# Edge steps in pairs of one block: a tile-ordered ring for gathered rows, two steps per PSUM sum, all scaling on GpSimd

**Profiler page.** How to read it: one execution, slowest core, us unless ns; L and a number is a source line. 1 busy time by engine, 2 the same in 40 slices (tenths; PEclk the granted TensorE clock), 3 DMA queues, 4 the chain that set the end, 5 groups by cost and what they waited for, 6 DMA issues and landing times. The chain is left out here.

```text
span 6983.4 us, 90989 instructions
## 1 busy us (share of the span) xinstructions
PE 4231.5 (61%) x19460; PEld 3407.4 (49%) x19461; DVE 2709.3 (39%) x5930; ACT 733.5 (11%) x1539; POOL 3083.8 (44%) x3149
## 2 busy tenths in 40 slices
PE   4688888888267665299434444444444444567991
PEld 3577777777155544177323333333334333444660
DVE  4222322322887765144333333333233333441005
ACT  0122222222000001022100000000000000011110
POOL 1166666665044432400446666662666666111004
PEclk8878888888699986699656655555555555558995
DMA  6444444544155533212321111111111111011113
GB/s 220 115 156 155 156 156 155 159 156 146 38 173 180 175 121 116 80 63 64 92 62 27 28 27 28 27 28 27 27 28 28 28 28 28 10 40 49 67 59 77
DMA packets 413373, 594.05 MB, mean 85 GB/s; under 512 B 95618, under 2 KB 319906, under 8 KB 411319
## 3 DMA queue, kind: packets, MB, share of 16 engines
q1 hardware_dynamic: 291467, 348.01, 14.9%
q0 software_dynamic: 104768, 200.65, 11.3%
q10 hardware_dynamic: 17052, 44.41, 1.7%
HBM read 390.13 MB, written 207.04 MB: 86 GB/s over the span
## 5 line engine op out<-in xcount | busy, mean ns | idle before, releaser
L1830 POOL DMA_INDIRECT big<-t_d,src_tiles x1564 | 1507.5, 964 | 948.4 <-issue 427.3
L2053 PE MATMUL v_bank<-big,v_oh 128*128 x3328 | 698.3, 384 | 1359.5 <-DVE big L1908 703.8
L2053 PEld LDWEIGHTS v_bank<-big,v_oh 128*128 128x128 f32 x3328 | 645.0, 290 | 1459.1 <-issue 1457.8
L639 POOL DMA_INDIRECT se_xj<-xl_d,se_idx x832 | 843.6, 1014 | 371.4 <-issue 240.8
L1908 DVE TENSOR_TENSOR big<-big,v_bank 128x64 f32 x1664 | 367.9, 221 | 1525.9 <-issue 1396.6
L736 PE MATMUL se_z_ps<-big,se_oht 128*128 x1664 | 582.1, 482 | 125.8 <-issue 102.7
L1010 PE MATMUL ae_bank<-ae_v,ae_oh 128*128 128x266 f32 x1664 | 446.8, 426 | 219.9 <-DVE big L994 182.9
L682 DVE TENSOR_TENSOR se_z<-se_z_ps,se_xj 128x528 f32<-128x528 f32 x416 | 290.0, 705 | 601.6 <-PE se_z_ps L736 360.7
L965 POOL TENSOR_TENSOR ae_v<-ae_v,ex 128x1536 f32<-128x1536 f32 x104 | 297.5, 2860 | 497.9 <-DMA ae_v<-xj_d 497.9
L758 PEld LDWEIGHTS se_al_ps<-atta,se_zt 128*128 128x128 f32 x3328 | 494.2, 227 | 25.9 <-issue 25.6
L1010 PEld LDWEIGHTS ae_bank<-ae_v,ae_oh 128*128 128x128 f32 x1664 | 337.7, 208 | 328.9 <-DVE big L994 214.2
(11 more groups left out here) (398 smaller groups left out, 5745.6 us busy)
## 6 DMA issues: line engine op xcount, KB each, us to landing
xj_d<-se_xj SPq DMA_DIRECT2D x208, 528.0 KB
ae_v<-xj_d SPq DMA_DIRECT2D x208, 528.0 KB
big<-t_d,src_tiles POOLq DMA_INDIRECT x1564
buf_d<-ex ACTq DMA_DIRECT2D x10, 2048.0 KB
e_xs<-buf_d SPq DMA_DIRECT2D x106, 128.0 KB
y_d<-e_y SPq DMA_DIRECT2D x106, 128.0 KB
se_xj<-xl_d,se_idx POOLq DMA_INDIRECT x832
v_xt<-xnt_d SPq DMA_DIRECT2D x98, 128.0 KB
```

The source lines that it names most:

```text
L639: nc.gpsimd.indirect_dma_start(half_of(u)[:, k, :], None, table, bass.IndirectOffsetOnAxis(ap=idx[:, u, k:k + 1], axis=0)).then_inc(landed ...
L1830: nc.gpsimd.indirect_dma_start(rows[:, t % RING, :], None, table, bass.IndirectOffsetOnAxis(ap=m.srct[:, t:t + 1], axis=0)).then_inc(lande ...
L2053: last = nc.tensor.matmul(bank[u][:, k * MH:(k + 1) * MH], oh[:, u, k, :], of_block(rows, at[k]), start=True, stop=True)
```

**Old kernel.**

| what | before |
|---|---|
| median of 3 runs | 6988.58 us (6986.56 to 6995.08) |
| the profiled execution | 6985.13 us, its span 6983.4 us |
| TensorE matmul, busy | 4231.5 us (61%) |
| GpSimd, busy | 3083.8 us (44%) |
| VectorE, busy | 2709.3 us (39%) |
| ScalarE, busy | 733.5 us (11%) |

**Task.**

```python
def _L0_gnn_ref(x, edge_index, edge_attr, W_l, b_l, W_r, b_r, att, bias):
    x_l = (x @ W_l + b_l).reshape(n, H, C)          # H = 8, C = 32
    x_r = (x @ W_r + b_r).reshape(n, H, C)
    src, dst = (edge_index[0], edge_index[1])
    x_j = x_l[src]
    g = jax.nn.leaky_relu(x_r[dst] + x_j, NEG_SLOPE)
    alpha = jnp.einsum('ehc,hc->eh', g, att) + jnp.log(edge_attr)[:, None]
    amax = jax.ops.segment_max(alpha, dst, num_segments=n)
    ex = jnp.exp(alpha - amax[dst])
    denom = jax.ops.segment_sum(ex, dst, num_segments=n)
    out = jax.ops.segment_sum(x_j * (ex / (denom[dst] + 1e-16))[..., None], dst, num_segments=n)
    return out.reshape(n, H * C) + bias

def gcn_conv(x, W, b, src, dst, n_nodes):            # called twice, 64 features
    h = x @ W
    ...
    agg = jax.ops.segment_sum(h[src] * norm[:, None], dst, num_segments=n_nodes)
    return agg + h * (dinv * dinv)[:, None] + b
```

**Patch.** Steps of a block now come in pairs ("windows"); a block with an odd number gets a step that no edge belongs to. That makes 880 steps in 110 groups, or 440 windows, each of one block. `edge_steps` works out the new tables (tile, slot and block, the tiles that a group needs, the windows that must be done before a tile group of 4 is free). The gathered rows are held in a ring of 6 groups of 4 tiles, in the score stage and in the convolutions (there 96 tiles before). SyncE waits for each tile group to land, counts it in, and frees the group two before it when its last window has been used. The score stage gathers each tile once (782 gathers instead of 832) and stores by tile. The aggregation loads each step's tile by an address from a table, scales all eight steps on GpSimd, sums two steps in one PSUM bank, and adds per window into one accumulator. In the convolutions the loads of the attention's rows move from SyncE to ScalarE's queue.

```diff
-NG = (NT + NB - 1 + GS - 1) // GS
+NG = (NT + 2 * NB - 1 + GS - 1) // GS
+NW = NS // 2
+WG = GS // 2
-RING = 96
+RG = 6
+RING = RG * GT          # GT = 4
 # score_edges, GpSimd
-                def gather(h, u, r):
-                    if at_least(h, 4):
-                        pool.wait_ge(landed[u], 16 * HS * r)
-                        pool.wait_ge(s["z_ready"], 2 * h - 6)
-                        pool.wait_ge(stored[u], 16 * r)
...
+                for tg in range(NTG):
+                    if tg >= RG:
+                        pool.wait_ge(s["free"], tg - RG + 1)
+                    for t in range(tg * GT, min((tg + 1) * GT, NT)):
+                        nc.gpsimd.indirect_dma_start(xj[:, t % RING, :], None, table,
+                                                     bass.IndirectOffsetOnAxis(ap=m.srct[:, t:t + 1], axis=0)).then_inc(landed[tg % RG], 16)
 # score_edges, SyncE
+                    sp.wait_ge(landed[u], 16 * (GT * (tg // RG) + hi - lo))
+                    sp.sem_inc(s["tiles_in"], 1)
+                    sp.dma_start(m.xj_d[lo:hi].rearrange("t p d -> p t d"), xj[:, lo % RING:lo % RING + hi - lo, :]).then_inc(stored[u], 16)
+                    if 2 <= tg < NTG - RG + 2:
+                        f = tg - 2
+                        windows = windows_before_free(nc, m, mybir.EngineType.SP, f)
+                        sp.wait_ge(s["z_ready"], windows)
+                        sp.wait_ge(stored[f % RG], 16 * (f // RG + 1))
+                        sp.sem_inc(s["free"], 1)
 # score_edges, VectorE: add
-                    nc.vector.tensor_tensor(z[:, u, k:k + 2, :], z_ps[v % 2][:, :, 0:LW], xj[:, u, k:k + 2, :],
-                                            ALU.add).then_inc(s["z_ready"], 1)
+                    for i in range(2):
+                        last = nc.vector.tensor_tensor(z[:, u, k + i, :], z_ps[v % 2][:, i, 0:LW], of_block(xj, slots[i]), ALU.add)
+                    last.then_inc(s["z_ready"], 1)
 # aggregate_edges, SyncE
-                    for i in range(2):
-                        sp.dma_start(v[:, w % 3, i * GS // 2:(i + 1) * GS // 2, 0:LW],
-                                     m.xj_d[bass.ds(2 * g + i, 1)].rearrange("a p (k d) -> (a p) k d", d=LW)).then_inc(landed[w % 3], 16)
+                    for k in range(GS):
+                        sp.dma_start(v[:, w % 3, k, 0:LW], block_rows(m.xj_d, tiles[k])).then_inc(landed[w % 3], 16)
 # aggregate_edges, GpSimd
-                    x, ex = scaled(w % 3, g, LOW, GS)
-                    nc.gpsimd.tensor_tensor(x, x, ex, ALU.mult).then_inc(s["high_ready"], 1)
+                    for i in range(2):
+                        k = slice(i * GS // 2, (i + 1) * GS // 2)
+                        x = v[:, w % 3, k, 0:D].rearrange("p k (h c) -> p k h c", h=H)
+                        nc.gpsimd.tensor_tensor(x, x, exps(g)[:, k, :].unsqueeze(3).to_broadcast([P, GS // 2, H, HC]),
+                                                ALU.mult).then_inc(s["x_ready"], 1)
 # aggregate_edges, VectorE
-                    x, ex = scaled(w % 3, g, 0, LOW)
-                    V.tensor_tensor(x, x, ex, ALU.mult).then_inc(s["low_ready"], 1)
-                        to = of_block((acc, acc1)[k % 2], blocks[k])
-                        V.tensor_tensor(to, to, bank[k][:, 0:AW], ALU.add).then_inc(s["added"], 1)
+                        to = of_block(acc, blocks[k])
+                        V.tensor_tensor(to, to, sums[(WG * w + k) % 6][:, 0:AW], ALU.add).then_inc(s["added"], 1)
-                V.tensor_tensor(acc[:, :, :], acc[:, :, :], acc1[:, :, :], ALU.add)
 # aggregate_edges, TensorE
-                        nc.tensor.matmul(bank[k][:, 0:AW], oh[:, w % 2, k, :], v[:, w % 3, k, :], start=True, stop=True)\
-                            .then_inc(s["summed"], 1)
+                        for i in range(2):
+                            last = nc.tensor.matmul(sums[(WG * w + k) % 6][:, 0:AW], oh[:, w % 2, 2 * k + i, :], v[:, w % 3, 2 * k + i, :],
+                                                    start=(i == 0), stop=(i == 1))
+                        last.then_inc(s["summed"], 1)
 # convolve, GpSimd
-                for g in range(TG):
-                    if g >= 2:
-                        pool.wait_ge(landed[g % 2], 16 * GS * (g // 2))
-                        pool.sem_inc(s["tiles_in"], 1)
-                    if g + NB // GS + 2 > RING // GS:
-                        pool.wait_ge(s["summed"], g + NB // GS + 2 - RING // GS)
-                    for t in range(g * GS, min((g + 1) * GS, NT)):
+                for tg in range(NTG):
+                    if tg >= RG:
+                        pool.wait_ge(s["free"], tg - RG + 1)
+                    for t in range(tg * GT, min((tg + 1) * GT, NT)):
 # convolve, SyncE
+                for tg in range(NTG):
+                    sp.wait_ge(landed[tg % RG], 16 * (GT * (tg // RG) + min(GT, NT - tg * GT)))
+                    sp.sem_inc(s["tiles_in"], 1)
+                    if 2 <= tg < NTG - RG + 2:
+                        windows = windows_before_free(nc, m, mybir.EngineType.SP, tg - 2)
+                        sp.wait_ge(s["summed"], windows)
+                        sp.sem_inc(s["free"], 1)
 # convolve, TensorE (VectorE's add then runs per window, not per step)
-                    for k in range(GS):
-                        last = nc.tensor.matmul(bank[u][:, k * MH:(k + 1) * MH], oh[:, u, k, :], of_block(rows, at[k]),
-                                                start=True, stop=True)
-                    last.then_inc(s["summed"], 1)
+                    for k in range(WG):
+                        for i in range(2):
+                            last = nc.tensor.matmul(bank[u][:, k * MH:(k + 1) * MH], oh[:, u, 2 * k + i, :], of_block(rows, at[2 * k + i]),
+                                                    start=(i == 0), stop=(i == 1))
+                        last.then_inc(s["summed"], 1)
```

More of the change, by code:

```diff
@@ L173, in edge_steps @@
-        bank = [ps(f"bank{i}") for i in range(4)]
+        part = lambda i, n: m.big0[:, i * SPAD:i * SPAD + n * P].rearrange("p (j e) -> p j e", e=P)
+        rw, fd, fl, fk, tsf = part(0, SJ), part(1, SJ), part(2, SJ), part(3, SJ), part(4, TJ)
+        bank = [ps(f"bank{i}") for i in range(6)]
         copied, padset = m.sem("es_copied"), m.sem("es_padset")
@@ L179, in edge_steps @@
         turned, turnedback, chain = m.sem("es_turned"), m.sem("es_turnedback"), m.sem("es_chain")
-        identset = m.sem("es_identset")
         zeroset, zeroed = m.sem("es_zeroset"), m.sem("es_zeroed")
-        tilesin, tilesf = m.sem("es_tilesin"), m.sem("es_tilesf")
-        ndst, ZT = NT // 2, 16
-        zeros = m.ex[:, 2 * NT:2 * NT + ZT * D]
+        tilesin, tilesf, tallin, tabled = m.sem("es_tilesin"), m.sem("es_tilesf"), m.sem("es_tallin"), m.sem("es_tabled")
+        half, ZT = NT // 2, 16
+        assert NT % 2 == 0 and half <= 512
+        zeros = m.ex[:, 0:ZT * D]
         x = m.big1[:, 0:NB * D].rearrange("p (b d) -> p b d", d=D)
@@ L237, in _ @@
                     rows = buf.shape[0] // P
-                    for lo in range(0, rows, ZT):
-                        hi = min(rows, lo + ZT)
-                        act.dma_start(buf[lo * P:hi * P, :].rearrange("(p b) d -> p (b d)", p=P), zeros[:, 0:(hi - lo) * D]).then_inc(zeroed, 16)
+                    for b0 in range(0, rows, ZT):
+                        b1 = min(rows, b0 + ZT)
+                        act.dma_start(buf[b0 * P:b1 * P, :].rearrange("(p b) d -> p (b d)", p=P), zeros[:, 0:(b1 - b0) * D]).then_inc(zeroed, 16)
                         n += 16
@@ L261, in _ @@
                     at = bass.IndirectOffsetOnAxis(ap=tidx[:, j:j + 1], axis=0)
-                    for rows, table in ((rs, m.src_p), (rd, m.dst_p), (rw, m.w_p)):
+                    for rows, table in ((rd, m.dst_p), (rw, m.w_p)):
                         nc.gpsimd.indirect_dma_start(rows[:, j, :], None, table.rearrange("(t e) -> t e", e=P), at)\
@@ L278, in _ @@
+                V.memset(padw[:, :], 1.0).then_inc(padset, 1)
+                c.did(V.memset(ones[:, :], 1.0))
                 dve.wait_ge(endsin, 48)
                 c.sync()
-                c.did(nc.vector.tensor_scalar(endb[:, :, :], ends[:, :, :], 7, None, ALU.arith_shift_right))
+                V.tensor_copy(endf[:, :, :], ends[:, :, :]).then_inc(spread, 1)
+                dve.wait_ge(ioted, 9)
+                dve.wait_ge(spreadback, 1)
+                for q, thr in ((1, lo), (0, hi)):
+                    for i in range(2):
+                        c.did(V.tensor_scalar(junk[:, i, :], bank[2 * q + i][:, 0:half], thr[:, 0:1], None, ALU.is_lt, ALU.add,
+                                              accum_out=counts[:, 1 - q, i:i + 1]))
+                    c.sync()
@@ L282, in _ @@
+                c.did(V.tensor_tensor(fl2[:, :], counts[:, :, 0], counts[:, :, 1], ALU.add))
                 c.sync()
[L283 removed]
+                first, past = fl2[:, 0:1], fl2[:, 1:2]
```

(102 more changed lines are left out.)

331 lines of the change are left out of this document (163 added, 168 removed).

**Estimate beforehand.** The prediction took TensorE to bound the scores, VectorE the aggregation before the change, and GpSimd's gathers the convolutions. Its terms, 82 - 130 - 60 = -108 us, gave 6880 us, between 6700 and 7040.

**Outcome.** The edit cost 5.4% of the run time.

The changed kernel takes 7369.69 us (median of 9 runs, 7333.66 to 7382.73) against 6987.57 us for the kernel before on the same chip: 1.0537 times as long, with a 95% interval of 1.0515 to 1.0558. That is 382 us slower, where 108 us faster was forecast.

The account below looks back on a forecast made before the run.

Parts of the forecast that it names:

- the scores at 82 us more: Score stage: 48 more steps at 1.71 us each cost 82 us, and fewer gathers buy nothing.
- the aggregation at 130 us less: Aggregation: 110 groups at 4.6 us take 506 us instead of 637, so 130 us saved.
- the convolutions at 60 us less: Convolutions: a gathered tile takes 1.44 us instead of 1.48, 60 us saved.
- TensorE is the limit: Scores: expansion, attention and transposes fill 386 of 400 us on TensorE, 1.71 us a step.
- the room on VectorE: Scores: the split addition lengthens VectorE's work, which was said to have room; no cost was put on it.
- VectorE is the limit before: Aggregation before: adds, one-hots, scaling and gaps fill 312 of 300 us on VectorE, 0.765 us a step.
- the term for the loads: Aggregation: eight loads by table address against three buffers keep GpSimd waiting some, estimated at 4.6 us a group.
- GpSimd's scaling, 3.8 us a group: Aggregation: GpSimd scales eight steps in 3.8 us, within the 4.6 us estimated for a group.
- these go by GpSimd's gathers: Convolutions: GpSimd's gathers set the time, 1.48 us each, 2317 us for 1564, including a 0.25 us stall.
- 5 us for sum and release: Convolutions: with some 5 us for sum and release, a group of four needs 5.0 to 5.9 us, against 5.9 before.
- the strongest on the other side: Convolutions: the small ring stalls each gather 0.1 us longer, 156 us, giving 7097 us in total; chance of slower 0.24.
- Its own row for VectorE before: Aggregation before: the profile row behind the claim that VectorE's work and gaps fill 312 of 300 us.

**Why the prediction was wrong.**

**Main cause.** The forecast was 108 us faster and the change was 382 us slower (ratio 1.0537). What made it slower is time in two instruction queues: register loads in VectorE's queue in the scores, which came out 255 us longer, and register loads and DMA issues in SyncE's queue in the aggregation, which came out 127 us longer. With both relieved, and everything else of the change kept, the kernel ran at 0.9866 of the time before. The forecast had put the scores at 82 us more, the aggregation at 130 us less and the convolutions at 60 us less; its terms were off by 173, 257 and 76 us.

**The scores.** The forecast said that TensorE is the limit, that 48 more steps cost 82 us, and that the split addition "lengthens VectorE's work, which has room". The limit and the cost of the steps fit the runs: with VectorE's register loads moved ahead of its waits, the stage took 1550 us against 1486 before, 64 us more, or 79 us when the 1% between the two chips is taken off. The step that failed is the room on VectorE. Its engine was busy for less than a third of the stage, but each pair of additions now needs two slot numbers from a table, a load of 0.53 us and 0.19 us for each value, in the order of its queue and right behind the wait for the scores. So the next additions came 1.26 and 1.90 us late in each group, TensorE waited for them, its granted clock over the stage fell from 0.81 to 0.77, and the stage took 1741 us. The same loads placed ahead of the wait took 171 us off the stage (1721 to 1550 us on one chip, the clock from 0.78 to 0.83). The smaller ring was not the pace, since it was the same in that run; nor was SyncE's counting and freeing, since with GpSimd doing the release itself the stage took 1762 us.

**The aggregation.** The forecast said that VectorE is the limit before. That fits the runs: relieved of the scaling and of half the additions its busy time fell from 523 to 323 us, and once the loads were out of the way the stage took less than before. The step that failed is the term for the loads: "eight loads by table address ... will keep GpSimd waiting some", 4.6 us a group, 130 us saved. The term was mis-sized, with no price for a load's issue or for reading its address. A group took 7.0 us, because SyncE issues a load every 0.52 us and reads eight registers in 2.8 us, 6.9 us in all, one after the other. Relieving that queue either way was enough: with four of the eight loads and their table entries on ScalarE's queue the stage took 456 us, and with all eight on SyncE but no table 496 us, against 775 with the change as it was and 649 before. Then GpSimd's scaling, 3.8 us a group, is most of what is left, as the forecast had it. In the Trainium skill, the page "Trainium Kernel Development and Optimization" says in its section "Key Constraints" that transfers issued from several engines share the same 16 DMA engines, and that issuing from several saves only the sequencer's issue time. The traces agree: 245 GB/s from one queue freed of the table, 267 GB/s from two, and 153 GB/s where the one queue was full.

**The convolutions.** The forecast said that these go by GpSimd's gathers, and put them at 1.44 us a gather, or 5.0 to 5.9 us for a group of four, 60 us saved. Its 5 us for sum and release came from no row. The gathers of the two convolutions took 2432 us instead of 2302, 1.56 us each instead of 1.47 (6.2 us a group), and GpSimd's stall was now the wait for SyncE's release. So the stall went the way that was named as the strongest on the other side (0.1 us more a gather), nearly in full: 130 of its 156 us. Yet the two stages took only 16 us more, 2508 against 2492. The step that failed there is that the gathers set the stage's end: before, the sums finished 84 and 78 us behind the last gather, in the changed kernel 28 us behind it. As these stretches read, longer gathers mostly ate up a lead that they had over the sums. No run tested this stage, and what paces the sums stays open.

**The sum.** The forecast's total rested on engines' busy time, their usual gaps and transfers, and left out what the queues do between instructions. Its own row for VectorE before held a sign: of the 312 us that it counted as work and gaps in 300 us of aggregation, 46.2 us were idle with "issue" as the reason, and there, too, VectorE's queue was reading eight numbers from a table for each group (0.60 us for the load alone). That the kernel with both queues relieved ran at 0.9866 of the time before, some 90 us of 6907 faster, close to the 108 us forecast for another kernel, is in part luck: the scores cost about what was forecast, the aggregation saved some 60 us more, and the convolutions saved none of their 60 us.

**What to carry to other kernels.**

An address that comes from a table is not free: count the register loads and the DMA issues of each queue per pass of the loop, and set their sum against the period, also on an engine that looks idle. Put such loads ahead of a wait that the queue has anyway, not between the wait and the work that others need next. Where a transfer's consumer waits while the DMA engines are half idle, look at the issuing queue first; here half of the issues and table entries, moved to an idle engine's queue, were worth 317 us. And before a saving is forecast from a stage's producer, see how far its consumer is behind when the producer ends.

**What the runs showed of the hardware.**

- A load of registers from SBUF took 0.53 us in VectorE's queue (two values) and in SyncE's (eight), and each value then 0.19 us (VectorE) or 0.15 us (SyncE) and a range assertion of 0.02 us: 2.8 us for eight values on SyncE with the gaps in between. A load of a single value took 0.31 us on VectorE and 0.27 us on SyncE.
- The issue of a 132 KB load took SyncE 0.33 us, and 0.52 us to the next with the address arithmetic. Issues of 528 KB in the kernel before took 0.54 us each.
- TensorE's granted clock was low in stretches behind its waits. In the scores of the changed kernel it waited 1.38 and 1.90 us for VectorE within the 4.3 us before 1205.4 us; the two stretches below, right after and some 10 us later, were granted 0.50 (1.2 GHz) and 1.00 (2.4 GHz), and the expansion of a pair took 2.1 us in the first and 1.1 us in the second. If the waits are what lowered it, which no run isolates, a short wait cost more than itself. The kernel before has such stretches too, but fewer: 0.81 over the stage against 0.77.

```profile
1205.00:1216.00 11.00, 10.55 (x40) 9.20 (x41) 3.54 (x7) 1.68 (x3) 8.28 (x8) 0.50 0.61 185
1217.50:1224.00 6.50, 5.44 (x43) 4.99 (x42) 2.31 (x6) 1.69 (x3) 2.33 (x3) 1.00 0.31 94
```
